# Layer norms of a graph network: variances and inverse roots of four tiles together, spread by on-chip transfers

### What does this kernel compute?

```python
def layer(x, params):
    Wr, Wo, b, g, be = params
    h = jnp.einsum('nd,rdk->rnk', x, Wr)
    msg = h[annotation_edges_type, src]
    agg = jax.ops.segment_sum(msg, dst, num_segments=n_nodes)
    out = jax.nn.relu(agg + x @ Wo + b)
    y = out + x
    mu = jnp.mean(y, axis=-1, keepdims=True)
    var = jnp.mean(jnp.square(y - mu), axis=-1, keepdims=True)
    y = (y - mu) * jax.lax.rsqrt(var + LN_EPS) * g + be
    return (y, None)
...
x = _layernorm(x + _L0_gnn_ref(x, ...), axis=-1)
x = _layernorm(x + _L1_gnn_ref(x, ...), axis=-1)
```

### What was edited?

- The variances of up to four tiles go into one PSUM bank: `mean` is now 128 x 32, and each tile's product writes 32 partitions, in the column part of the array at 0, 32, 64 or 96. One logarithm and one exponential serve the group.
- In each group of 32 rows, 16 hold the root of the upper 64 features' nodes and 16 that of the lower. A DMA issued by ScalarE for each tile reads 32 rows and writes each to four neighbouring partitions, into the tile's square buffer, from which VectorE reads it.
- ScalarE also copies the centred tile out of PSUM (`st.x`), so the bank is given back after the square.
- `MORE_ON_PE = -1e9` leaves every centring a plain float32 product.
- The shift of the source tiles moves to ScalarE; node and target tiles have none. There are 11 square buffers, a ring of 5 for gathers, and a new rank in `Plan`.

```diff
-RING = 6
+RING = 5
-SQUARES, ROOTS, HALVED = 3, 2, 2
-MORE_ON_PE = 0.0
+SQUARES, ROOTS, HALVED = 11, 2, 1
+GROUP, PATIENCE = 4, 6.0
+MORE_ON_PE = -1e9
+AHEAD = 20.0
...
-                    rank = (start + (0 if self.urgent(st) else LATER), ready)
+                    rank = (start, ready - AHEAD if self.urgent(st) else ready)
...
+    def next_group(self):
+        waiting = self.queue["v"][:GROUP]
+        if not waiting:
+            return []
+        ready = waiting[-1][0]
+        if len(waiting) < GROUP:
+            ready = max(ready, waiting[0][0] + PATIENCE)
+        group = Step(MEANS, ("group", len(self.groups)))
+        group.members = [st for _, st in waiting]
+        return [(ready, group)]
...
-        mean = sb("mean", [128, 128])
+        mean = sb("mean", [128, 32])
...
-                    pool.memset(mean[part, part], 1.0 / D).then_inc(s["picked"], 1)
+                    pool.memset(mean[part, 16 * half:16 * half + 16], 1.0 / D).then_inc(s["picked"], 1)
...
-                def variance(st):
-                    pe.wait_ge(s["square"], st.n + 1)
-                    bank_used(pe, "v", st)
-                    pe.matmul(product_bank("v", st)[:, 0:COLS], mean[:, :], sq_buf[st.n % SQUARES], start=True,
-                              stop=True).then_inc(s["v"], 1)
+                def variances(group):
+                    pe.wait_ge(s["square"], group.members[-1].n + 1)
+                    bank_used(pe, "v", group)
+                    for st in group.members:
+                        at = 32 * st.place
+                        last = pe.matmul(product_bank("v", group)[at:at + 32, 0:COLS], mean[:, :],
+                                         sq_buf[st.n % SQUARES], start=True, stop=True, tile_position=(0, at))
+                    last.then_inc(s["v"], 1)
...
                 def square(st):
+                    whole = st.kind == LAYER and st.h is None
                     act.wait_ge(s["q"], st.n + 1)
                     if st.n >= SQUARES:
-                        act.wait_ge(s["v"], st.n - SQUARES + 1)
+                        act.wait_ge(s["z"], st.n - SQUARES + 1)
+                    if whole:
+                        act.activation(st.x, product_bank("q", st)[:, 0:COLS], ACT.Identity, bias=left_out(st))
+                    else:
+                        act.activation(st.x, product_bank("q", st)[:, 0:COLS], ACT.Copy)
                     act.activation(sq_buf[st.n % SQUARES], product_bank("q", st)[:, 0:COLS], ACT.Square,
-                                   bias=left_out(st) if st.kind == LAYER and st.h is None else 0.0
+                                   bias=left_out(st) if whole else 0.0
                                    ).then_inc(s["square"], 1)
...
+                def inverse_roots(group):
+                    v, used = group.v, 32 * len(group.members)
+                    roots = root_buf[v % ROOTS][0:used, :]
+                    act.wait_ge(s["v"], v + 1)
+                    if v >= ROOTS:
+                        act.wait_ge(s["z"], plan.groups[v - ROOTS].members[-1].n + 1)
+                    act.activation(roots, product_bank("v", group)[0:used, 0:COLS], ACT.Ln, bias=eps[0:used, 0:1]
+                                   ).then_inc(s["ln"], 1)
+                    act.wait_ge(s["ln"], v + 1)
+                    act.activation(roots, roots, ACT.Exp, scale=-0.5).then_inc(s["rstd"], 1)
+
+                def spread(st):
+                    act.wait_ge(s["rstd"], st.group.v + 1)
+                    roots = root_buf[st.group.v % ROOTS]
+                    each_four_times = bass.AP(roots[:, :].tensor, 32 * st.place * COLS, [[COLS, 32], [0, 4], [1, COLS]])
+                    act.dma_start(sq_buf[st.n % SQUARES], each_four_times).then_inc(s[f"spread{st.n % SQUARES}"], 16)
+
+                def norm(st):
+                    act.wait_ge(s["z"], st.n + 1)
+                    act.activation(st.x, st.x, ACT.Identity, bias=vec[:, st.layer, 3:4]).then_inc(s["norm"], 1)
...
                 def scaled(st):
-                    centered, rstd = product_bank("q", st)[:, 0:COLS], rstd_buf[st.n % ROOTS]
-                    dve.wait_ge(s["rstd"], st.n + 1)
...
+                    slot_of = st.n % SQUARES
+                    dve.wait_ge(s[f"spread{slot_of}"], 16 * (st.n // SQUARES + 1))
+                    if st.kind == LAYER:
+                        done = dve.scalar_tensor_tensor(out=st.x, in0=st.x, scalar=vec[:, st.layer, 2:3],
+                                                        in1=sq_buf[slot_of], op0=ALU.mult, op1=ALU.mult)
                     else:
-                        done = dve.tensor_tensor(st.x, centered, rstd, ALU.mult)
+                        done = dve.tensor_tensor(st.x, st.x, sq_buf[slot_of], ALU.mult)
                     done.then_inc(s["z"], 1)
```

More of the change, by code:

```diff
@@ L43 @@
 LOAD, LAYER, SKIP, LAST, ADD, OUT = "load", "layer", "skip", "last", "add", "out"
-SUM, TURN, GOES, KIND = "sum", "turn", "goes", "kind"
+SUM, TURN, GOES, KIND, MEANS = "sum", "turn", "goes", "kind", "means"
 class Step:
@@ L52, in __init__ @@
         self.p = self.f = self.n = self.h = self.l = self.a = self.g = self.k = self.use = None
+        self.group = self.place = self.v = None
         self.rows = self.agg = self.other = self.before = self.after = None
@@ L56, in of @@
         return self.tile[0] == what
-FIFO = {"mm", "v", "square", "rstd", "evac", "first", "low", "z", "norm", "pick", "scan", "add", "unstage", "join",
+FIFO = {"mm", "v", "square", "rstd", "spread", "evac", "first", "low", "z", "norm", "pick", "scan", "add", "unstage", "join",
         "put", "get", "gather", "fetch_stage", "fetch_other", "store_sums", "fetch_relations"}
 ENGINE = {"p": "PE", "mm": "PE", "q": "PE", "v": "PE", "high": "ACT", "square": "ACT", "rstd": "ACT", "evac": "ACT",
-          "first": "DVE", "low": "DVE", "z": "DVE", "norm": "DVE", "pick": "DVE", "scan": "DVE", "add": "DVE",
+          "first": "DVE", "low": "DVE", "z": "DVE", "norm": "ACT", "pick": "DVE", "scan": "DVE", "add": "DVE",
           "unstage": "DVE", "join": "DVE", "put": "POOL", "get": "POOL", "gather": "POOL", "gather_target": "POOL",
           "scatter": "POOL", "fetch_rows": "SP", "fetch_stage": "SP", "fetch_agg": "SP", "fetch_other": "SP",
-          "fetch_relations": "SP", "save": "SP", "store_sums": "SP", "store_rows": "SP"}
-COST = {"mm": 0.84, "v": 0.84, "high": 0.58, "square": 0.57, "rstd": 1.34, "evac": 0.58, "first": 0.67, "low": 0.65,
-        "z": 0.67, "norm": 0.48, "pick": 0.64, "scan": 1.22, "add": 0.65, "unstage": 0.9, "join": 0.3, "put": 12.2,
+          "fetch_relations": "SP", "save": "SP", "store_sums": "SP", "store_rows": "SP", "spread": "ACT"}
+COST = {"mm": 0.84, "v": 0.9, "high": 0.58, "square": 1.14, "rstd": 1.34, "spread": 0.1, "evac": 0.58, "first": 0.67, "low": 0.65,
+        "z": 0.67, "norm": 0.62, "pick": 0.64, "scan": 1.22, "add": 0.65, "unstage": 0.9, "join": 0.3, "put": 12.2,
         "get": 12.2, "gather": 12.8, "gather_target": 12.2, "scatter": 12.2}
-HOLDS = {"first": "p", "evac": "p", "join": "p", "z": "q", "rstd": "v", "scan": "mm"}
-SEEN, LANDED, GATHERED = 0.2, 7.0, 6.0
+HOLDS = {"first": "p", "evac": "p", "join": "p", "square": "q", "rstd": "v", "scan": "mm"}
+SEEN, LANDED, GATHERED, SPREAD = 0.2, 7.0, 6.0, 5.0
 class Plan:
@@ L84, in __init__ @@
         self.next_sum, self.nodes_stored, self.slot_free = 0, [], {}
-        self.held = []
+        self.held, self.groups = [], []
         self.bank_free, self.holder, self.holds = [0.0] * BANKS, [None] * BANKS, dict.fromkeys(AT_MOST, 0)
@@ L120, in ring @@
         if kind == "square":
-            return back("v", SQUARES)
+            return back("z", SQUARES)
         if kind == "v":
@@ L124, in ring @@
         if kind == "rstd":
-            return back("z", ROOTS)
+            if i < ROOTS:
+                return 0.0
+            last = self.groups[i - ROOTS].members[-1]
+            return at["z"][last.n] if len(at["z"]) > last.n else None
         if kind in ("high", "low"):
@@ L137, in ring @@
             first = self.landed.get(("relations", l), None if l < LAYERS else 0.0)
-            if st.g and (len(at["scan"]) < st.g or first is None):
+            if st.g >= AT_MOST["mm"] and len(at["scan"]) <= st.g - AT_MOST["mm"]:
                 return None
-            return None if first is None else max(first, room, at["scan"][st.g - 1] if st.g else 0.0)
+            return None if first is None else max(first, room)
         if kind == "scan":
@@ L187, in run @@
                 engine = ENGINE[kind]
-                for j, (ready, st) in enumerate(waiting[:1] if kind in FIFO else waiting):
+                for j, (ready, st) in enumerate(self.next_group() if kind == "v" else waiting[:1] if kind in FIFO else waiting):
                     buffer = self.ring(kind, st)
@@ L198, in run @@
             _, start, kind, j, st = best
-            self.queue[kind].pop(j)
+            if kind == "v":
+                self.groups.append(st)
```

(29 more changed lines are left out.)

### Where does the old version spend its time?

One profiled execution on the slowest core, in us unless ns is written; L12 is line 12 of the kernel. 1 busy time (PEld: TensorE's weight loads), 2 busy tenths in 40 slices (PEclk: granted clock), 3 DMA queues, 4 the chain that ended last, 5 costly groups with the idle time before them and its releaser, 6 DMA issues. The chain is left out here.

```text
span 5999.5 us, 69266 instructions
## 1 busy us (share of the span) xinstructions
PE 5746.8 (96%) x18244; PEld 3026.1 (50%) x18244; DVE 5014.9 (84%) x7726; ACT 4085.9 (68%) x6953; POOL 3979.7 (66%) x3021
## 2 busy tenths in 40 slices
PE   5899998899999999999999999999999899999997
PEld 3345554455555555555555455455554455555553
DVE  5989987788888888898888888888898788887774
ACT  3786788567667667676676676676766645547885
POOL 6778877883865848838648568388388887161854
PEclk8999999999999999999999999999999999999998
DMA  6622210321321232222223124123133543122332
GB/s 67 56 56 60 52 36 2 66 40 26 61 45 29 43 62 30 39 61 37 37 49 47 32 37 64 30 36 62 31 53 70 97 69 67 48 78 78 104 103 56
DMA packets 269643, 317.36 MB, mean 53 GB/s; under 512 B 133428, under 2 KB 149867, under 8 KB 269268
## 3 DMA queue, kind: packets, MB, share of 16 engines
q0 software_dynamic: 137600, 85.68, 14.4%
q1 hardware_dynamic: 131668, 227.25, 13.9%
HBM read 201.32 MB, written 109.30 MB: 52 GB/s over the span
## 5 line engine op out<-in xcount | busy, mean ns | idle before, releaser
L796 POOL DMA_INDIRECT ring<-message_sums,owner x2000 | 2674.5, 1337 | 1242.4 <-issue 598.8
L986 ACT ACTIVATE work<-bank,eps 128x500 f32<-128x500 f32 x1775 | 1192.7, 672 | 930.7 <-PE bank L940 763.4
L940 PE MATMUL bank<-work,mean 128*128 128x500 f32 x3550 | 1758.5, 587 | 31.4 <-ACT work L961 24.8
L905 PE MATMUL bank<-work,w_all 128*128 128x500 f32 x2500 | 1242.3, 588 | 28.6 <-DVE work L1051 6.6
L922 PE MATMUL bank<-picked,rel 128*128 128x500 f32 x2500 | 1136.9, 584 | 4.8 <-DVE scanned L1013 1.5
L988 ACT ACTIVATE work<-work 128x500 f32<-128x500 f32 x1775 | 1101.3, 620 | 56.6
L1002 DVE SCALAR_TENSOR_TENSOR picked<-kind,source 128x500 f32<-128x500 uint8 x1650 | 1031.7, 672 | 85.7 <-PE bank L922 76.6
L1088 DVE SCALAR_TENSOR_TENSOR work<-bank,vec,work 128x500 f32<-128x500 f32 x1250 | 907.7, 731 | 196.9 <-PE bank L905 106.5
L933 PE MATMUL bank<-high,center_r 128*128 128x500 f32 x1348 | 933.1, 692 | 21.7 <-DVE low L1059 19.0
L969 ACT ACTIVATE high<-work,vec 128x500 fp32r<-128x500 f32 x961 | 670.9, 704 | 394.1 <-PE bank L934 315.1
L940 PEld LDWEIGHTS bank<-work,mean 128*128 128x128 f32 x3550 | 635.0, 190 | 531.3 <-issue 385.6
(11 more groups left out here) (105 smaller groups left out, 5874.2 us busy)
## 6 DMA issues: line engine op xcount, KB each, us to landing
message_sums<-sums SPq DMA_DIRECT2D x275, 250.0 KB
agg_rows<-message_sums SPq DMA_DIRECT2D x220, 250.0 KB
ring<-message_sums,owner POOLq DMA_INDIRECT x2000, 3.9
rows<-in_x SPq DMA_DIRECT2D x100, 250.0 KB
out<-rows SPq DMA_DIRECT2D x100, 250.0 KB
rows<-message_sums SPq DMA_DIRECT2D x55, 250.0 KB
stage<-in_edge_type SPq DMA_DIRECT2D x100, 125.0 KB, 4.7
source_rows<-source SPq DMA_DIRECT2D x25, 250.0 KB, 2.2
```

The costliest lines, as they stand in the source:

```text
L796: pool.indirect_dma_start(dest[:, c * D:(c + 1) * D], None, a, bass.IndirectOffsetOnAxis(ap=index[:, at:at + 1], axis=0)).then_inc(done, 16)
L905: last = pe.matmul(dest[:, 0:COLS], weight(st), st.x, start=True, stop=agg is None, skip_group_check=True)
L940: pe.matmul(product_bank("v", st)[:, 0:COLS], mean[:, :], sq_buf[st.n % SQUARES], start=True, stop=True).then_inc(s["v"], 1)
L986: act.activation(rstd, product_bank("v", st)[:, 0:COLS], ACT.Ln, bias=eps[:, 0:1]).then_inc(s["ln"], 1)
```

### How long did it take before?

| | |
|---|---|
| median of 3 runs | 6001.06 us (6000.78 to 6012.1) |
| profiled execution, its own time | 6001.25 us |
| its span | 5999.5 us |
| mean granted TensorE clock | 0.986 |
| TensorE (PE) busy | 96% |
| VectorE (DVE) busy | 5014.9 us, 84% |
| ScalarE (ACT) busy | 4085.9 us, 68% |
| GpSimd (POOL) busy | 3979.7 us, 66% |
| ScalarE, logarithms (L986) and exponentials (L988) | 1192.7 and 1101.3 us |
| ScalarE, upper halves (L969, L971) | 926.0 us |

### What was predicted before the run?

TensorE was taken to set the pace: variances lose 1000 us, plain centerings add 510 us, leaving about 5260 us of work. With 340 us idle, the forecast was 5600 us, range 5370 to 5850.

### Did it help?

New time over old: 1.0809, so slower.

The kernel takes 6490.26 us (median of 4 runs, 6481.16 to 6496.1) against 6000.92 us before: a ratio of 1.0809, 95% interval 1.0791 to 1.0828. It is 489 us slower, where 400 us less were forecast.

What follows compares the result with a forecast made beforehand.

Steps and rivals of the forecast that it cites:

- Four column parts stream together: Variances on TensorE: four tiles' variances in four column parts take about 1.1 us a group; 444 groups make 490 us, saving 1000 us.
- Plain centrings add 510 us of TensorE: 1348 centerings, formerly split into two passes of 0.23 us, take two of 0.42 us: 0.38 us more each, 510 us.
- All of TensorE's work: TensorE's work after removing 1000 us of variances and adding 510 us of plain centerings: about 5260 us.
- An issue costs ScalarE 0.27 us: ScalarE's queue: each of the 1775 added transfer issues was priced at 0.27 us.
- The forecast's sum for ScalarE: ScalarE sheds logarithms, exponentials and upper halves, gains 1775 copies and 1775 issues: near 3700 us, not overtaking TensorE.
- 28% more DMA share fits: DMA engines: the transfers move 454 MB more, 28% more share judged by 227 MB taking 13.9%, and this fits.
- The longer chain is hidden by ten lanes: Each tile's step grows some 10 us, to about 20; ten lanes take about 36 us, hiding it except at start and target tail.
- 340 us of idle time: TensorE's idle time, put at 340 us instead of 253 because waits grow at the start and in the target tail.
- The way to slower, about 6500 us: Column parts run one after another, the 1490 us stay, 510 us and idle time are added; chance of slower 0.08.

### Why was the prediction wrong?

The forecast was 5600 us, from 5370 to 5850; the kernel took 6490 us. The main cause is the 1775 on-chip transfers of 250 KB: left out, with all else in its place, the kernel takes 5819 us, so they cost 671 us, and the change without them would be 2.7% faster than the kernel before, where 6.7% was forecast. Against the forecast TensorE was idle for 520 us more and busy for 365 us more.

**Four column parts stream together.** Right. The forecast put the variances of four tiles together at 1.1 us; the trace shows eight passes in 0.98 us, where one after another at 0.42 us they would take 3.36 us. The Trainium skill, page "TensorE: Matmul & The Clock Gate", section "Measured speedup vs the span model", has 2.38 times for three column parts; the trace agrees in kind, with 3.4 times for four. The groups were taken to be full, 444 of them; there were 545.

**Plain centrings add 510 us of TensorE.** The forecast priced each plain centring at two passes of 0.42 us. The passes still take that at the full clock, so this stands. All of TensorE's work was put at 5260 us; it was busy for 5427 us without the transfers and for 5625 us with them. The groups come to 545 times 0.98 us, 534 us in place of 490. The forecast had no term for the clock: 726 us at 1.2 GHz with the transfers, 314 us without, 168 us before. A pass takes twice as long there (0.83 us from one to the next), so at most half of what came on top is lost, 279 us with the transfers and 73 us without; some 50 us stay unplaced.

**An issue costs ScalarE 0.27 us.** This was the step that failed first. The price was read from single loads of SyncE. Here four transfers of 250 KB start together; the shortest issue took 0.55 us, the mean 0.98 us, the longest 3.9 us, 1745 us in all in place of 480 us. Issued by SyncE the same transfers took 0.54 us at least and 0.60 us in the median, so a load's price was not theirs on either engine. In 1411 of the 1745 us ScalarE computed nothing; in 334 us it computed beside the issue. The forecast's sum for ScalarE is also wrong: 4086 us less 1720 and 926, plus 1065 and 480, make 2985 us, not near 3700. The trace has 3029 us of computing and 4440 us with the issues, so ScalarE still was not the busiest engine; what hurt was when it was held. Carrying a fifth of the bytes in as many rows, the transfers were issued in 0.63 us on average and the kernel took 5985 us: three quarters of their cost, 506 of 671 us in issues and landings together, is bytes, not the number of transfers.

**28% more DMA share fits.** The size was near, 33.5% measured, but the conclusion was not: a mean share says nothing of a burst. In one round, from 3033.0 to 3036.6 us of the trace, the DMA engines were 84% busy while ScalarE was held by its issues. With the transfers issued by SyncE and nobody awaiting them, the kernel still took 6033 us, 214 us over the 5819 us that the same order takes without transfers, with TensorE waiting 174 us for node rows in place of 88.

**The longer chain is hidden by ten lanes.** The forecast let the other tiles cover the filling of a group and the transfer in each tile's chain. This is the step that cost most: 340 us of idle time were forecast and 860 us came; without the transfers it was 390 us. Counting lanes assumes that TensorE takes whatever tile is ready. It takes its instructions in a fixed order; when a burst of issues keeps ScalarE from computing for 5 us, the next group's squares are late and TensorE stands at that group's variances, whatever else is ready behind them. Its wait for squares is 296 us after the change, 126 us with an order planned for issues of 0.98 us, 45 us with the issues on SyncE, 48 us with no transfers. On one path the 671 us split so: moving the issues to SyncE, with a new order planned for that, gave back 257 us (6234 us); no longer awaiting the landing gave another 201 us (6033 us), and 206 us where ScalarE issued in the changed kernel's own order; traffic and SyncE's queue are the last 214 us (5819 us). How much of those is the queue alone stays open. The 257 us are not the price of ScalarE's time alone. The kernel's planner had ordered the work for issues of 0.1 us; told the real 0.98 us, with the issues left on ScalarE, it gave a kernel of 6265 us, 225 us less, and only 31 us behind the one with the issues on SyncE. So most of the 257 us can be had by an order that reckons with the issues; but no order tried brought the kernel with whole, awaited transfers under 6234 us. The Trainium skill, page "DMA: Bandwidth & Descriptors", section "Issuing engines are not separate DMA queues", says that a second issuing engine saves only the sequencer's own time, "which is usually small relative to the DMA itself". These runs agree: the issue took 0.98 us on average, against 5.5 us in the median from issue to landing. For ScalarE it was still more than the 0.68 us that its own copy of the tile takes.

**The way to slower, about 6500 us.** The number that the forecast gave for its strongest way to slower is near the measured one by chance. It had the column parts run one after another, and they stream.

### What carries over to other kernels?

A transfer issued by a computing engine takes that engine's time, and in a burst an issue grows with the bytes ahead of it: multiply the count by the price in a burst, not by that of a lone load of another shape. Where the order of work is planned ahead, give the plan that price first: here this was worth 225 us, nearly as much as moving the issues to an engine that has nothing to compute (257 us, with a new order too). Spreading one row to four partitions by DMA moves four times the bytes of the row; what the array and ScalarE save by working on a quarter must be set against that. Where engines work in a fixed order, slack counted in lanes did not cover stalls of 5 us on one engine.

### What did the runs show of the hardware?

- Four column parts of the array took eight float32 passes of 500 columns in 0.98 us, 3.4 times as fast as one by one.
- A transfer that read 32 rows and wrote each to four partitions, 250 KB, took 0.55 us at least to issue on ScalarE and 0.54 us on SyncE, up to 3.9 and 4.2 us with others under way; the 250 KB loads of node rows took 0.27 us on SyncE. With a fifth of the bytes in as many rows the median issue hardly moved (0.62 to 0.61 us) and the mean fell from 0.98 to 0.63 us.
- ScalarE computed in 334 of the 1745 us that its issues took.
- After TensorE had been busy for 1.02 us of 3.70 us, its clock was granted at 0.51 over the next 3.4 us, with the engine fully busy in them; the kernel spent 726 us at the lower level, and 314 us without the transfers (a mean of 0.973 over 5816.9 us).
